# A reservoir recurrence with feed-forward and attention work in its gaps: TensorE's filler products in column tiles, two long additions on VectorE, and no scaled copy of the drive

## The edit

- Every filler product and 16-bit transpose is split into four pieces of 32 columns of the stationary operand, each writing 32 rows of the result, like the coupling. `transpose_x2` and `transpose_qk` (f32) stay whole.
- The bias is added to a whole group's drive (128x512) at once on VectorE, in slot 14; GpSimd does so only for the first group. The shift of `x2` moves to VectorE as well, in slot 10; its scaling moves from slot 10 to slot 9, and one maximum from slot 9 to slot 10.
- The scaled copy of the drive on ScalarE is gone: the fourth stage's linear terms are kept unscaled, and `rest` applies `RATE[3]`. The factors of `cubic` are folded into its constants, and `rest` is a plain subtraction in three of four stages.

```diff
+    LIN4 = {name: factor / RATE[3] for name, factor in LIN4.items()}
...
-    LIFT = [1 + 1 / RATE[0], 1.0, 1.0, 1 + 1 / (3 * RATE[3])]
+    OUT_SCALE = [1.0, 1.0, 1.0, RATE[3]]
+    SQUARE = [(o * k ** 3 / 3) ** 0.5 for o, k in zip(OUT_SCALE, IN_SCALE)]
+    LIFT = [o * k * (1 + more) for o, k, more in zip(OUT_SCALE, IN_SCALE, (1 / RATE[0], 0.0, 0.0, 1 / (3 * RATE[3])))]
...
-                    if rec and not last and stage == 2:
-                        hold(pool, ("drive_loaded", n * (16 * J) + 32 * J), ("v2_ready", step_of(n, t + 1)),
-                             ("dp_3_ready", step_of(n, t + 1)), ("drive_scaled", step_of(n, t + 1)))
-                        add_bias(t)
...
-                    if down and s == 10:
-                        shift_x2()
...
-                        if stage == 2 and not (last and s == SLOTS - 2):
-                            wait(act, "dp_4_ready", step_of(n, t))
-                            scale_drive((t + 1) % TS, step_of(n, t + 2))
...
-                        wait(dve, "drive_scaled", step_of(n, t) + 1)
-                        with_p(dp_4, LIN4["p"], drive_scaled[:, t % 2, :], "dp_4_ready")
+                        with_p(dp_4, LIN4["p"], drive[:, t, :], "dp_4_ready")
...
-                    nc.vector.scalar_tensor_tensor(out=rest[:, :], in0=cubic[:, :],
-                                                   scalar=-k * (RATE[3] if stage == 3 else 1.0), in1=linear[:, :],
-                                                   op0=ALU.mult, op1=ALU.add).then_inc(S["rest_ready"], 1)
+                    if stage < 3:
+                        nc.vector.tensor_tensor(rest[:, :], linear[:, :], cubic[:, :], ALU.subtract
+                                                ).then_inc(S["rest_ready"], 1)
+                    else:
+                        nc.vector.scalar_tensor_tensor(out=rest[:, :], in0=linear[:, :], scalar=RATE[3], in1=cubic[:, :],
+                                                       op0=ALU.mult, op1=ALU.subtract).then_inc(S["rest_ready"], 1)
...
+                def shift_x2():
+                    wait(dve, "x2_scaled", at(n, 2, 1, 1))
+                    nc.vector.tensor_tensor(x2[:, :], x2[:, :], ada_shift[:, :], ALU.add).then_inc(S["x2_ready"], 1)
+
+                def next_drive():
+                    wait(dve, "drive_loaded", n * (16 * J) + 32 * J)
+                    wait(dve, "dp_4_ready", step_of(n, TS))
+                    nc.vector.tensor_tensor(drive[:, :, :], drive_raw[:, :, :],
+                                            bias_N[:, :].unsqueeze(1).broadcast_to([P, TS, NJ]), ALU.add
+                                            ).then_inc(S["drive_ready"], 1)
...
+                DRIVE_SLOT = 14
                 for s in range(SLOTS):
                     if rec:
                         begin(s)
+                    if rec and not last and s == DRIVE_SLOT:
+                        next_drive()
...
+                    if down and s == 9:
+                        scale_x2()
                     if down and s == 10:
-                        scale_x2()
+                        shift_x2()
...
-                    if up and s in (8, 9, 11, 12):
-                        largest_h({8: 0, 9: 1, 11: 2, 12: 3}[s])
+                    if up and s in (8, 10, 11, 12):
+                        largest_h({8: 0, 10: 1, 11: 2, 12: 3}[s])
...
+            COLUMNS = [slice(B * j, B * j + B) for j in range(J)]
...
-                        m = nc.tensor.transpose(ps_T3h[:, P * c:P * c + P], y_low[:, P * c:P * c + P], ident_h[:, :])
+                        for cols in COLUMNS:
+                            m = nc.tensor.transpose(ps_T3h[cols, P * c:P * c + P], y_low[:, P * c:P * c + P][:, cols],
+                                                    ident_h[:, :])
...
-                        m = mm(ps_up[c % 2], r1T[:, k, :], w1_q[:, k, N * c:N * c + N], k == 0, k == KC - 1)
+                        for cols in COLUMNS:
+                            m = mm(ps_up[c % 2][cols, :], r1T[:, k, cols], w1_q[:, k, N * c:N * c + N], k == 0, k == KC - 1)
...
-                        m = nc.tensor.transpose((ps_T3h, ps_T4h)[k][:, P * c:P * c + P], h_low[:, P * f:P * f + P],
-                                                ident_h[:, :])
+                        for cols in COLUMNS:
+                            m = nc.tensor.transpose((ps_T3h, ps_T4h)[k][cols, P * c:P * c + P],
+                                                    h_low[:, P * f:P * f + P][:, cols], ident_h[:, :])
...
-                        m = mm(ps_down, hT[:, c, :], w2_q[:, c, :], c == 0, c == FC - 1)
+                        for cols in COLUMNS:
+                            m = mm(ps_down[cols, :], hT[:, c, cols], w2_q[:, c, :], c == 0, c == FC - 1)
...
-                    m = mm(ps_qkv[w][:, features], x2T[:, c, :], W_x[:, c, N * w:N * w + N][:, features],
-                           c == 0, c == KC - 1)
+                    for cols in COLUMNS:
+                        m = mm(ps_qkv[w][cols, features], x2T[:, c, cols], W_x[:, c, N * w:N * w + N][:, features],
+                               c == 0, c == KC - 1)
```

More of the change, by code:

```diff
@@ L114, in reservoir_ffn_attention_kernel @@
         drive_raw, drive = (carve(TS * NJ).rearrange("p (t n) -> p t n", t=TS) for _ in range(2))
-        drive_scaled = sb("drive_scaled", [P, 2, NJ])
         q_ring = sb("q_ring", [P, TS, NJ])
@@ L187, in reservoir_ffn_attention_kernel @@
             w_rounded w_ready wf_step wf_ps bias_shifted gains_ready
-            drive_ready drive_scaled square_ready cubic_ready rest_ready state_ready qT_ready tanh_ready ic_ready q_clipped
+            drive_ready square_ready cubic_ready rest_ready state_ready qT_ready tanh_ready ic_ready q_clipped
             p_rawed p_ready v1_ready v2_ready lin2_ready lin3_ready lin4_ready
@@ L284, in load_drive @@
                 if not (isinstance(n, int) and n == 0):
-                    hold(sp, ("drive_ready", step_of(n, 0)))
+                    hold(sp, ("drive_ready", n))
                 for j in range(J):
@@ L401, in _ @@
             pool.wait_ge(S["consts_ready"], CONSTS)
-            def add_bias(t):
-                nc.gpsimd.tensor_tensor(drive[:, t, :], drive_raw[:, t, :], bias_N[:, :], ALU.add
-                                        ).then_inc(S["drive_ready"], 1)
             pool.wait_ge(S["drive_loaded"], 16 * J)
-            for t in range(TS):
-                add_bias(t)
+            nc.gpsimd.tensor_tensor(drive[:, :, :], drive_raw[:, :, :], bias_N[:, :].unsqueeze(1).broadcast_to([P, TS, NJ]),
+                                    ALU.add).then_inc(S["drive_ready"], 1)
             def scales(name, k, sumsq, mx, width, mean, base):
@@ L435, in factor_x1 @@
                     nc.gpsimd.tensor_tensor(rms_x, var_x, minus_half[:, 0:1], ALU.pow).then_inc(S["x1_rms"], 1)
-                def shift_x2():
-                    hold(pool, ("x2_scaled", at(n, 2, 1, 1)))
-                    nc.gpsimd.tensor_tensor(x2[:, :], x2[:, :], ada_shift[:, :], ALU.add).then_inc(S["x2_ready"], 1)
                 def head_factors(w):
@@ L504, in square @@
             def square(cur, stage):
-                nc.scalar.activation(sq[:, :], cur, ACT.Square, scale=IN_SCALE[stage] / 3 ** 0.5
+                nc.scalar.activation(sq[:, :], cur, ACT.Square, scale=SQUARE[stage]
                                      ).then_inc(S["square_ready"], 1)
[L508 to L514, removed]
             def magnitudes(k, i):
@@ L860, in finish_rest @@
                     t, stage = divmod(s, STAGES)
-                    cur, k, step = state_of(s), IN_SCALE[stage], step_of(n, t)
+                    cur, step = state_of(s), step_of(n, t)
                     q = state_of(s - stage)
@@ L892, in later_terms @@
                     elif stage == 3 and not (last and t == TS - 1):
-                        wait(dve, "drive_ready", step_of(n, t + 2))
+                        wait(dve, "drive_ready", n + 1 + (t + 1) // TS)
                         wait(dve, "p_ready", step_of(n, t + 2))
```

## What the kernel has to compute

```python
def _derivative(q, p, drive, coupling, bias):
    i_couple = jnp.tanh(q) @ coupling.T
    dq = q - q ** 3 / 3.0 - p + drive + i_couple + bias
    dp = EPSILON * (q + ALPHA - BETA * p)
    return (dq, dp)
...
x = x + _L0_ffn_ref(_L0_cond_ref(cond_2048, cond_2048, x, coupling, bias), w1, w2)   # scan over 64 steps, then
                                                                                     # w1 (512->2048), gelu, w2
x = x + _L1_ffn_ref(_L1_cond_ref(x, cond_2048[:, None, :], ...), weight, bias)       # qkv, softmax, projections
```

## Baseline

| | before |
|---|---|
| median time | 903.14 us |
| profiled execution | 901.6 us, span 899.8 us |
| busy, share of the span | TensorE 91%, VectorE 80%, ScalarE 56%, GpSimd 29% |
| granted TensorE clock | 0.995 of full speed |
| chain that ended last | TensorE 60%, VectorE 21%, issue 6%, DMA 4%, ScalarE 4%, GpSimd 2% |
| recurrence products (L1095, coupling) | 8192 records, 278.2 us busy |
| VectorE 128x512 reduction (L925) | 64 times, 676 ns each |
| GpSimd bias addition (L405) | 64 times, 491 ns each |

### Its profile

How to read it: one execution, slowest core, us unless ns; L and a number is a source line. 1 busy time by engine, 2 the same in 40 slices (tenths; PEclk the granted TensorE clock), 3 DMA queues, 4 the chain that set the end, 5 groups by cost and what they waited for, 6 DMA issues and landing times.

```text
span 899.8 us, 35961 instructions
## 1 busy us (share of the span) xinstructions
PE 814.5 (91%) x12536; PEld 526.2 (58%) x12536; DVE 717.3 (80%) x2976; ACT 505.9 (56%) x1414; POOL 260.9 (29%) x401
## 2 busy tenths in 40 slices
PE   4877889999999999999999999999997888888896
PEld 2433546667676766667676666767665654545442
DVE  3989898999999899999989999998941165656547
ACT  1588556666666666766666676666674223222205
POOL 1011313342432433253343334343254210000000
PEclk9999999999999999999999999999999899999999
DMA  6933101110110111011011101111121243324504
GB/s 180 356 104 148 33 23 37 27 43 22 37 41 20 40 31 41 20 41 41 18 41 32 41 18 43 32 27 31 26 83 36 73 135 101 102 75 108 186 1 187
DMA packets 68172, 60.26 MB, mean 67 GB/s; under 512 B 11021, under 2 KB 53005, under 8 KB 67597
## 3 DMA queue, kind: packets, MB, share of 16 engines
q1 hardware_dynamic: 68108, 59.42, 22.2%
HBM read 34.21 MB, written 12.58 MB: 52 GB/s over the span
## 4 chain that ended last, share of the span: by engine, by line
PE 60%; DVE 21%; issue 6%; DMA 4%; ACT 4%; POOL 2%; SPq 2%; DVEq 0%; POOLq 0%; ACTq 0%
PE PS L1095 55%; DMA big<-in_w_T 3%; DVE rest L879 2%; DVE small L925 2%; DVE z L904 2%; DVE qT L913 2%; DVE cubic L864 2%; PE PS L1178 1%; PE PS L1301 1%; POOL small L448 1%; DVE W_x L1015 1%; DVE x L945 1%; DVE lin L834 1%; DVE arena L1039 1%; DVE big L763 1%
## 5 line engine op out<-in xcount | busy, mean ns | idle before, releaser
L1095 PE MATMUL PS<-W_c,tanhT 128*32 128x128 f32 x8192 | 278.2, 277 | 47.7 <-ACT tanhT L683 34.3
L1095 PEld LDWEIGHTS PS<-W_c,tanhT 128*32 128x32 f32 x8192 | 209.3, 110 | 140.1 <-ACT tanhT L683 119.4
L1095 PE MATMUL PS<-W_x,arena 128*128 128x256 f32 (+1 forms) x784 | 232.4, 409 | 1.4 <-ACT arena L603 1.4
L683 ACT ACTIVATE tanhT<-qT 128x64 f32<-128x64 f32 x510 | 102.3, 248 | 201.5 <-DVE qT L913 201.4
L1095 PEld LDWEIGHTS PS<-W_x,arena 128*128 128x128 f32 x784 | 134.2, 190 | 50.2 <-issue 30.7
L448 POOL TENSOR_TENSOR small<-small,minus_half 128x16 f32<-128x16 f32 x32 | 95.0, 2970 | 3.6 <-POOL small L444 2.0
L904 DVE TENSOR_TENSOR z<-PS,rest 128x64 f32<-128x64 f32 x384 | 67.5, 216 | 17.1 <-PE PS L1095 14.5
L864 DVE SCALAR_TENSOR_TENSOR cubic<-sq,z 128x128 f32<-128x128 f32 x192 | 57.1, 297 | 20.7 <-ACT sq L505 20.6
L879 DVE SCALAR_TENSOR_TENSOR rest<-cubic,lin 128x128 f32<-128x128 f32 x192 | 70.2, 366 | 0.1
L913 DVE STREAM_TRANSPOSE qT<-z 128x64 f32<-128x64 f32 x384 | 69.3, 218 | 0.1
L1095 PE MATMUL PS<-wo,arena 128*128 128x512 bf16 x256 | 66.3, 381 | 0.0
(11 more groups left out here) (142 smaller groups left out, 1302.9 us busy)
## 6 DMA issues: line engine op xcount, KB each, us to landing
big<-in_w_T SPq DMA_DIRECT2D x2, 4096.0 KB, 18.2
W_x<-big SPq DMA_DIRECT2D x32, 256.0 KB
arena<-in_x SPq DMA_DIRECT2D x64, 64.0 KB, 1.9
q_tok<-q_ring SPq DMA_DIRECT2D x256, 16.0 KB, 1.8
x_tok<-in_x SPq DMA_DIRECT2D x64, 64.0 KB, 1.9
x_dram<-x SPq DMA_DIRECT2D x64, 64.0 KB, 1.7
v_dram<-v_tok SPq DMA_DIRECT2D x64, 64.0 KB, 1.6
W_x<-v_dram SPq DMA_DIRECT2D x64, 64.0 KB, 2.2
```

The source lines that it names most:

```text
L683: nc.scalar.activation(tanhT[:, half(i)], qT[:, half(i)], ACT.Tanh, scale=RATE[stage] if stage < 3 else 1.0).then_inc(S["tanh_ready"], 1)
L1095: return nc.tensor.matmul(o, a, b, start=start, stop=stop)
```

## Expected

It took TensorE, never free in a slot, as the bound, with VectorE a close second. Seams 1.5, transposes -0.9 and VectorE 0.6 gave 1.2 us a group, 19 us over 16 groups: 884 us, 8 in 10 between 866 and 902.

## On the chip

Run time went up by 6.9%.

The kernel after took 965.07 us (964.29 to 965.70) against 902.67 us before: 1.0686 times as long, 95% interval 1.0663 to 1.0709. It is 62 us slower.

A forecast was written before the change was run, and what follows sets the result against it.

The forecast's parts named there:

- seams: Delays at TensorE's changes between kinds of product; tiled fillers win back about half, 0.15 us a slot, 1.5 us a group.
- lost to transposes: Transposes on TensorE, cut into 32 pieces at the coupling's pace, take longer: 0.9 us a group lost.
- 0.6 from VectorE: Removing GpSimd's long addition saves VectorE time; two 128x512 additions cost some back: about 0.6 us a group gained.
- that sum: Per group in the recurrence: 1.5 - 0.9 + 0.6 = 1.2 us gained, over 16 groups 19 us.
- way to the other side: More instructions save no seam; 0.9 us for transposes and 0.3 in slot 10 stay: 922 us; slower 0.14.
- change of kind: TensorE switching between coupling, f32 and bf16 products: about 0.12 us each time, two or three a slot.

## Afterwards

### Why the prediction was wrong

The main cause of the slowdown is that TensorE's loop jumps back to code that has to be read again. Split into pieces, one pass of the loop grew from 1248 to 1848 matmul and weight-load records, and it no longer stayed at hand between passes. At each of the 11 jumps back the first coupling of the group waited 3.3 to 4.1 us and another 2.1 to 2.7 in its middle, 66.2 us in all, and each wait ended 2.3 to 3.3 us after an instruction packet had started. TensorE, idle that long, then had its clock granted at 0.50 for about 7 us, twice for about 10 (0.92 on average from 200 to 640 us, 1.00 before). With the same pieces and the loop written out the kernel took 877.91 us instead of 965.07: 87.2 us, 7.9 us a jump. With the kernel before and only its loop made two groups long, nothing split, it took 924.46 us instead of 902.37, with the same kind of stall. With only the f32 projections left whole a pass had 1560 records: its code stayed, no instruction was read from 200 to 600 us, and the kernel took 895.81 us without a stall.

The Trainium skill, "Runtime: NRT & Kernel Launch", section "Instruction fetch mechanics", says that a taken branch to code outside the current window of two pages, 256 instructions each, forces a read before work goes on, and puts TensorE's store at 2048 instructions. The trace agrees on the stall. It doesn't agree with a window of two pages: passes of 1248 and 1560 records, more than 512 instructions, jumped back without a read. A pass of 1848 did not stay, and each pass has other instructions beside those, so the runs give the limit only as lying between these two passes.

Point by point:

- The prediction took a slot's work as the whole of it: 1.5 us a group from seams, 0.9 lost to transposes, 0.6 from VectorE, 16 groups, 19 us, and 884 us in the end. The step that failed is that sum: it has no term for the code itself. It counted four times as many filler instructions and asked only what they cost while they run, not where they are read from. With the loop written out the rest of the change gains 24.5 us (902.37 to 877.91), near the forecast 19, so the error is the missing 87. The nearness is in part luck: the split is worth 0.69 us a group, where 1.5 less 0.9 was forecast, but the transposes gained about 0.10 us twice a group where they were to lose, so the seams gave about 0.5, an estimate from these figures.
- Its way to the other side, 922 us, had the pieces saving no seam and the transposes dear. That isn't what happened: a slot went from 2.51 to 2.39 us, and the loss sat at one place of each group.
- The seams. It said that pieces run in the coupling's own tiles save half the seams. Shown: from the start of the coupling to the filler behind it went from 1.01 to 0.90 us, from an f32 product (two records, which the prediction took for two products) to the next work from 0.54 to 0.43. The Trainium skill, "TensorEngine Tiling (Array Packing)", "Key Properties", says that a change of tiling mode drains TensorE; the 0.1 us between the coupling and a whole filler agrees. Not every change of kind has a seam, as the prediction had it: four whole bf16 products held TensorE 0.88 us to an f32 product behind them (424.81 to 425.69 in the kernel before), 0.96 to a coupling, and in pieces 0.87 to an f32 product. The split is worth 11.0 us, 0.69 us a group (888.89 us with everything else, 877.91 with the split and no loop). One reason that is shown for the small gain: the chain now ends last more often. Between 200 and 600 us TensorE waited for tanh 21.3 us (40 times) with the pieces written out, 3.7 us (11 times) with whole fillers.
- The transposes. It put 0.9 us a group on them, at the coupling's pace of 1.01 us for 32. This term had the wrong sign: 32 pieces hold TensorE 0.44 us (409.04 to 409.48), eight whole ones 0.54 (421.19 to 421.73 in the kernel before). The pace was taken from records of f32 products; these pieces are 16-bit.
- VectorE. It expected 0.6 us a group from taking GpSimd's long addition away and doing two on VectorE. With that part alone, TensorE's work whole, the kernel took 888.89 us, 13.5 us less, 0.84 us a group. The mechanism held: the addition beside GpSimd's went from 1.37 to 0.28 us, and the two new ones take 0.68 each. That run also has the plain subtraction and lacks the scaled copy; what each of them gave was not tried.

### What to carry to other kernels

Before an engine's loop is given more instructions, count what one pass holds, and look at the instruction queue inside the loop's stretch: no packets there means that the pass stays at hand. Here 288 records more in a pass (1560 to 1848) brought a stall at every jump back, worth 7.9 us each; writing the loop out kept the gain, since the reads of straight code showed no wait. Splitting some of the fillers between column-tiled products can be worse than splitting none: with the f32 projections left whole the kernel took 895.81 us, with every filler whole 888.89. A change between whole and tiled cost about 0.1 us.

### What the runs showed of the hardware

- A pass of 1248 or 1560 records ran 12 times with no instruction read between 200 and 600 us; with 1848 the whole stretch had reads, 86 packets (1.41 MB) in 400 us, about ten a pass. Reading nearly as much showed no wait without the jump (75 packets).
- Behind all 11 stalls, each with a first wait of 3.3 to 4.1 us, the clock was 0.50 for about 7 to 10 us, so a wait for code was paid twice. With two groups in a pass and waits of 1.93 to 2.47 us this came behind two of five.
- A jump back within code that stayed at hand showed no cost: 0.54 us from the transposes to the next coupling with it and without it.
- 32 pieces of a 16-bit transpose took 0.44 us, 14 ns each with the load of their weights, less than the 0.54 us of eight whole ones (both to the start of the next coupling).
